# A recommendation tower on one core: first fields and hand-overs ahead of the folding's waits, twelve look-ups, and z1's sums moved by DMA into three blocks

## The chip, the cores and the metric

The kernel runs on one core of a Trainium2 chip. The metric is the device time of one execution in microseconds. The kernel before took 165.54 us (median of three runs, 164.69 to 165.93); the profiled execution took 166.01 us.

## The reference

A batch of 512 samples has 26 categorical fields. Each field's id picks a row of 32 numbers from that field's table, so `e` is 512 x 26 x 32. Two compressed interaction layers are summed over the 32 embedding positions, joined with 16 dense inputs, and go through three dense layers.

```python
x1 = einsum('bik,bjk,hij->bhk', e, e, W1) + b1      # W1: 128 x 26 x 26
x2 = einsum('bik,bjk,hij->bhk', x1, e, W2) + b2     # W2: 128 x 128 x 26
z  = concat([x1, x2], axis=1).sum(axis=-1)          # 512 x 256
h  = relu(concat([z, dense_ctx], 1) @ W_top1 + b_top1)   # 272 -> 512
h  = relu(h @ W_top2 + b_top2)                           # 512 -> 256
y  = h @ W_top3                                          # 256 -> 1
```

All values are fp32.

## The kernel before

**The idea.** Both layers are polynomials in the fields: z1 is a sum over pairs of fields, z2 a sum over triples. The kernel folds W1 into W2 once (`fold_t`, then `fold`), sums pairs and triples of field values over the 32 positions for each sample, and multiplies the sums with the folded weights. Since order doesn't matter within a pair or a triple, symmetric weights are added together (the hand-overs) and only one of each is kept.

**Tiles and names.** The batch is four tiles of 128 samples. For a tile, `emb` holds the gathered rows, `emb_t` the same with the embedding position along partitions (one 32x32 block transposition per field, `place_fields`, L408), `pairs` the products of two fields, and `diag` the fields spread block-diagonally so that a matmul sums over the 32 positions of four samples at once. Pairs come in a LOW part (both fields among 0 to 13, 105 of them) and a HIGH part (both among 14 to 25, with the single fields and a constant). `make_triples` (L689) multiplies `pairs` with `diag` on TensorE: eight runs for LOW and eight for HIGH, four matmuls each; ScalarE copies each run from PSUM into `triples` (L840) and counts `tri_used`. A fp32 matmul shows as two passes in the profile, so the eight and eight runs are 128 passes. `make_z` then forms z2 with 44 matmuls (88 passes, L704) and z1 with six: two for the pairs that lie in LOW and HIGH (L709), and four (L714) for the 168 products of a high and a low field. Those lie in `triples` as 12 partitions of 14 rows, and ScalarE first stacks them into four partition groups (`stack`, L849, four copies).

**The start.** GpSimd issues one gather (an indirect DMA, L316) per tile and field, in order: 104 in all, less 10. The 10 are looked up: four small tables are loaded whole, VectorE makes a one-hot matrix from the ids (`make_one_hot`, L481 and L484), TensorE multiplies it with the tables (L653), ScalarE copies the result into `found` (which takes the place of W2), and VectorE masks and sums it (`look_up`). Meanwhile W1 is transposed for z1 (L605), and W2 is folded, field by field, in the order 14 to 25, 5 to 13, 0 to 4 (L631), ScalarE copying each result out and counting `fold_used`. VectorE works through an order written out by hand: memsets, W1's sums, one-hot, waits for 12 folded fields, then middle fields, four hand-overs, the LOW pairs of tile 0 (`multiply_low(0)`), and the remaining hand-overs, each behind a wait on `fold_used`; then `place_fields` for fields 14 to 25, base and HIGH pairs, and the HIGH hand-overs. TensorE transposes the folded weights (L639) when `added` says so. Between VectorE's long operations stand memsets of one column (`let_pool_read`, L371), during which GpSimd can get at SBUF.

**The loop.** For tile n TensorE does `make_z`, the first layer, then tile n+1's triples between the pieces of the other layers. The first LOW triples of tile n+1 wait for `diag_ready`, which VectorE gives when all 26 fields of that tile are in place. TensorE, ScalarE and VectorE run in their own order and meet by semaphores. SyncE only loads weights ahead of the loop and stores the output behind it; its copies go out in the order of the code.

## Time and profile before

| | |
|---|---|
| median of three runs | 165.54 us (164.69 to 165.93) |
| profiled execution | 166.01 us, span 164.2 us |
| TensorE matmul busy | 153.4 us, 93% of the span |
| VectorE busy | 101.5 us, 62% |
| GpSimd busy | 96.2 us, 59% |
| ScalarE busy | 84.0 us, 51% |
| mean granted TensorE clock | 0.969 |

Busy time of TensorE is modelled from the starts of its instructions, so 93% says that it had work at nearly all times, not that it ran at its peak. The rows below give starts in us from the span's beginning. "x128" is a count of instructions that a line merges. What stands in brackets in a row is the time for which the engine was idle before it, and what ended that.

### The profile page before, as it was taken

The numbers are of one execution on the slowest core, as the hardware profiler recorded it, in microseconds if no ns is written. First come the engines' busy times: TensorE is split into PE (matmuls) and PEld (weight loads), VectorE is DVE, ScalarE is ACT, GpSimd is POOL, SyncE is SP. The second block draws the span as 40 slices with busy tenths as digits, with TensorE's granted clock in tenths as the row PEclk, the third lists the DMA queues.
The fourth block names the chain that finished last, engine by engine and source line by source line (L and its number), as shares of the span: only waits on it lengthen the run. The fifth ranks groups of instructions, "written<-read, shape, count | busy, mean of one in ns | idle before, by whom it ended". The sixth has DMA issues, their size and how long they took to land.

```text
span 164.2 us, 3816 instructions
## 1 busy us (share of the span) xinstructions
PE 153.4 (93%) x1310; PEld 148.5 (90%) x1310; DVE 101.5 (62%) x619; ACT 84.0 (51%) x237; POOL 96.2 (59%) x103
## 2 busy tenths in 40 slices
PE   6699999836999999999999999999999999999984
PEld 6689999625999999999999999999999999999983
DVE  4632839999999999799598379407927960000010
ACT  5569988784646770144576014456701355680111
POOL 6777877777777777777777777777775000000000
PEclk9999999985599999999999999999999999999999
DMA  5978620010100000010110010001001000000000
GB/s 108 379 170 203 193 81 12 12 16 12 20 12 14 16 12 12 12 20 12 12 20 12 12 16 12 12 12 16 11 13 15 0 0 0 0 0 0 4 0 0
DMA packets 5674, 6.09 MB, mean 37 GB/s; under 512 B 2218, under 2 KB 4734, under 8 KB 5660
## 3 DMA queue, kind: packets, MB, share of 16 engines
q1 hardware_dynamic: 2556, 4.31, 8.1%
q0 software_dynamic: 3040, 1.55, 7.1%
q8 instruction: 6, 0.10, 0.2%
q14 instruction: 8, 0.07, 0.1%
q10 hardware_dynamic: 64, 0.07, 0.1%
HBM read 5.91 MB, written 0.00 MB: 36 GB/s over the span
## 4 chain that ended last, share of the span: by engine, by line
PE 73%; POOL 9%; issue 8%; DVE 5%; DMA 3%; ACT 1%
PE tri_ps L689 32%; PE z_ps L704 24%; POOL emb L316 9%; PE h_ps L733 7%; PE h_ps L749 4%; PE h_ps L714 2%; DMA emb<-in_tbl,idx 2%; DVE fold_t L453 2%; DVE emb_t L408 1%; DMA idx<-in_ids 1%; PE y_ps L759 1%; PE h_ps L709 1%; PE tri_ps L733 1%; DVE pairs L378 1%; DVE diag L275 1%
## 5 line engine op out<-in xcount | busy, mean ns | idle before, releaser
L316 POOL DMA_INDIRECT emb<-in_tbl,idx x94 | 94.5, 1006 | 28.9 <-issue 28.3
L689 PE MATMUL tri_ps<-diag,pairs 128*112 128x108 f32 (+1 forms) x512 | 53.1, 266 | 0.8 <-ACT diag L275 0.8
L689 PEld LDWEIGHTS tri_ps<-diag,pairs 128*112 128x112 f32 (+1 forms) x512 | 52.0, 181 | 1.9 <-issue 1.9
L840 ACT COPY triples<-tri_ps 112x352 f32<-112x352 f32 (+1 forms) x64 | 31.1, 486 | 18.2 <-PE tri_ps L689 17.9
L704 PE MATMUL z_ps<-triples,fold 106*128 106x128 f32 (+1 forms) x352 | 40.0, 275 | 0.0
L704 PEld LDWEIGHTS z_ps<-triples,fold 106*128 106x128 f32 (+1 forms) x352 | 39.6, 192 | 0.0
L378 DVE TENSOR_TENSOR pairs<-emb_t 128x384 f32<-128x384 f32 (+13 forms) x108 | 35.7, 398 | 0.2
L408 DVE STREAM_TRANSPOSE emb_t<-emb 128x448 f32<-128x448 f32 (+3 forms) x16 | 9.4, 589 | 21.9 <-DMA emb<-in_tbl,idx 12.0
L587 DVE TENSOR_SCALAR h_sb<-tri_ps,vec_sb 128x128 f32<-128x128 f32 x2 | 0.6, 347 | 24.8 <-PE tri_ps L733 24.8
L275 DVE COPY diag<-emb_t 32x256 f32<-32x256 f32 (+3 forms) x54 | 15.2, 282 | 0.9
L856 ACT ACTIVATE z_sb<-z_ps,b2x 128x128 f32<-128x128 f32 x4 | 1.5, 367 | 27.8 <-PE z_ps L704 27.8
L371 DVE MEMSET gap<- 128x1 f32 x219 | 12.9, 59 | 0.4
L631 PE MATMUL tri_ps<-w1s,w_sb 128*128 128x184 f32 x52 | 12.6, 324 | 0.0
L631 PE MATMUL tri_ps<-w1c,w_sb 128*128 128x168 f32 x52 | 11.7, 306 | 0.0
L453 DVE TENSOR_TENSOR fold_t<-fold_t,cross 128x84 f32<-128x84 f32 (+23 forms) x50 | 11.4, 293 | 0.0
L865 ACT ACTIVATE h_sb<-h_ps,vec_sb 128x128 f32<-128x128 f32 x14 | 4.0, 367 | 11.2 <-PE h_ps L733 8.4
L849 ACT COPY stacked<-triples 12x512 f32<-12x512 f32 (+1 forms) x16 | 9.0, 563 | 0.3
L631 PEld LDWEIGHTS tri_ps<-w1c,w_sb 128*128 128x128 f32 x52 | 9.0, 190 | 0.0
L830 ACT COPY cross<-tri_ps 128x168 f32<-128x168 f32 x26 | 8.4, 324 | 0.0
L631 PEld LDWEIGHTS tri_ps<-w1s,w_sb 128*128 128x128 f32 x52 | 8.4, 191 | 0.0
L749 PE MATMUL h_ps<-h_sb,wt_sb 128*128 128x128 f32 x56 | 7.5, 278 | 0.5 <-ACT h_sb L865 0.5
L733 PE MATMUL h_ps<-z_sb,wt_sb 128*128 128x128 f32 x56 | 7.5, 282 | 0.0
(101 smaller groups left out, 155.3 us busy)
## 6 DMA issues: line engine op xcount, KB each, us to landing
emb<-in_tbl,idx POOLq DMA_INDIRECT x94, 2.4
wt_sb<-in_W_top SPq DMA_DIRECT2D x2, 512.0 KB, 9.3
w_sb<-in_L_rec_W SPq DMA_DIRECT2D x1, 768.0 KB, 5.6
triples<-in_late_ids SPq DMA_DIRECT2D x1, 625.0 KB
w_sb<-in_L_rec_W SPq DMA_DIRECT2D x1, 576.0 KB, 7.0
triples<-in_tbl SPq DMA_DIRECT2D x4, 125.0 KB
w_sb<-in_L_rec_W SPq DMA_DIRECT2D x1, 338.0 KB, 4.2
w_sb<-in_L_rec_W SPq DMA_DIRECT2D x1, 320.0 KB, 7.8
```

The source lines that it names most:

```text
L275: last = copy(diag[rows, :, g, first:stop], emb_t[rows, :, first:stop])
L316: nc.gpsimd.indirect_dma_start(out=emb[:, t, col:col + EMB], out_offset=None, in_=tables[f], in_offset=bass.IndirectOffsetOnAxis(ap=idx[:, ...
L371: nc.vector.memset(gap[:, at:at + 1], 0.0)
L378: last = nc.vector.tensor_tensor(pairs[:, :, at:at + n_i], emb_t[:, :, i:i + n_i], emb_t[:, :, j:j + 1].broadcast_to([P, SLOTS, n_i]), ALU ...
L408: nc.vector.transpose(emb_t[:, :, first:stop].rearrange("p s f -> p f s"), emb[:, n, first * EMB:stop * EMB].rearrange("p (f k) -> p f k", ...
L453: return nc.vector.tensor_tensor(dst, dst, source, ALU.add)
L631: last = nc.tensor.matmul(tri_ps[:, bank, at:at + weights.shape[1]], w2_sb[:, l, :], weights, start=True, stop=True)
L689: last = nc.tensor.matmul(tri_ps[0:ROWS[t], run % BANKS, q * width:(q + 1) * width], pairs[:, s, START[t]:START[t + 1]], diag[:, s, :, :]. ...
L704: last = nc.tensor.matmul(z_ps[:, 0:P], fold[0:ROWS[t], t, l, :], triples[0:ROWS[t], t, l, :], start=(t == LOW and l == FROM[t]), stop=(t ...
L733: last = nc.tensor.matmul(bank[:, cols], weight, x, start=(part == 0 and first), stop=(part == 2), skip_group_check=True)
L749: last = nc.tensor.matmul(bank[:, m * P:(m + 1) * P], wt2_sb[:, c, m * P:(m + 1) * P], h1_sb[:, c, :], start=(c == 0 and (m == 0 or shared ...
L840: nc.scalar.copy(dst[:, :, r * width:(r + 1) * width], tri_ps[0:ROWS[t], run % BANKS, 0:width * THIRD].rearrange("p (b l) -> p l b", l=THI ...
```

## The change

Four things are changed.

1. The gathers of tile 0's fields 0 to 6 count on a semaphore of their own, and VectorE transposes and multiplies these fields (`multiply_first(range(0, 7))`) ahead of its wait for the first 12 folded fields. Hand-overs 4 to 8 of the low order are made ahead of fields 7 to 13; behind them come fields 7 to 13, and then the remaining hand-overs. A product of more than 10 fields is made in two halves, with a memset between, in every tile.
2. Twelve units are looked up in place of ten, so 92 gathers remain. The one-hot comes from `(id xor first row) < 8` in integers, two tensor_scalars without a memset between them. The ids for it are loaded right behind the first piece of W2. The sixth bank of results is `h2_ps`, and the third group of low transpositions waits for it.
3. z1's weights are kept in one line and transposed as three blocks of 128, 126 and 98 rows. SyncE moves the 352 sums by five DMAs from `triples` into `summed`, laid out alike, and z1 takes three matmuls. ScalarE's `stack` and VectorE's `w1q` copies and their clearing are gone.
4. Smaller: the order of `added` and the constants that go with it.

```diff
-QUAD = P // 4
-STACKS = -(-N_LOW // 4)
+CROSS_FIELDS = [range(0, 5), range(5, N_HIGH)]
+LOW_FIRST = P - FOLDED_HIGH
+Z1_ROWS = [P, SUMMED[LOW] - LOW_FIRST + len(CROSS_FIELDS[0]) * N_LOW, len(CROSS_FIELDS[1]) * N_LOW]
+Z1_MOVES = 5
...
-EARLY, MOST = 4, 12
+EARLY, MOST = 4, 9
+HALF = 7
+LONGEST = 10
...
-LOOKED_UP = [(1, 4), (1, 6), (1, 10), (1, 11), (2, 4), (2, 6), (2, 10), (3, 4), (3, 6), (3, 10)]
+LOOKED_UP = [(1, 4), (1, 6), (1, 10), (1, 11), (2, 4), (2, 6), (2, 10), (2, 11),
+             (3, 4), (3, 6), (3, 10), (3, 11)]
...
             for i, (first, stop) in enumerate(W2_PIECES):
                 sp.dma_start(w2_sb[:, first:stop, :], w2[:, first:stop, :]).then_inc(w2_in[i], 16)
-            sp.dma_start(late_idx, late_ids.broadcast_to([TABLE_PARTS, looked * P])).then_inc(late_ids_in, 16)
+                if i == 0:
+                    sp.dma_start(late_idx, late_ids.broadcast_to([TABLE_PARTS, looked * P])).then_inc(late_ids_in, 16)
...
+            def move(rows, k, to, values):
+
+                sp.dma_start(summed[to:to + rows, k, :], values).then_inc(summed_in, 16)
+
+            for n in range(TILES):
+                low, high = triples[:, LOW, ONE, :], triples[:, HIGH, ONE, :]
+                if n:
+                    sp.wait_ge(z_ready, 2 * n)
+                sp.wait_ge(tri_used, 2 * RUNS * n + RUNS)
+                move(LOW_FIRST, 0, FOLDED_HIGH, low[0:LOW_FIRST, :])
+                move(SUMMED[LOW] - LOW_FIRST, 1, 0, low[LOW_FIRST:SUMMED[LOW], :])
+                sp.wait_ge(tri_used, 2 * RUNS * (n + 1))
+                move(FOLDED_HIGH, 0, 0, high[N_HIGH:SUMMED[HIGH], :])
+                for k, c in enumerate(CROSS_FIELDS, 1):
+                    move(len(c) * N_LOW, k, Z1_ROWS[k] - len(c) * N_LOW,
+                         triples[c.start:c.stop, HIGH, 0:N_LOW, :])
...
-            nc.vector.memset(w1q[:], 0.0).then_inc(cleared, 1)
...
-            nc.vector.memset(stacked[:], 0.0).then_inc(zeroed, 1)
...
-            for q in range(4):
-                m = len(range(q, N_LOW, 4))
-                last = nc.vector.tensor_copy(w1q[:, 0:m, q, 0:N_HIGH],
-                                             w1c[:, :, q:N_LOW:4].rearrange("h c m -> h m c"))
...
-                    last = nc.vector.tensor_tensor(
-                        pairs[:, :, at:at + n_i], emb_t[:, :, i:i + n_i],
-                        emb_t[:, :, j:j + 1].broadcast_to([P, SLOTS, n_i]), ALU.mult)
+                    halves = 2 if n_i > LONGEST else 1
+                    for half in range(halves):
+                        if half:
+                            let_pool_read()
+                        slots = slice(half * SLOTS // halves, (half + 1) * SLOTS // halves)
+                        last = nc.vector.tensor_tensor(
+                            pairs[:, slots, at:at + n_i], emb_t[:, slots, i:i + n_i],
+                            emb_t[:, slots, j:j + 1].broadcast_to([P, SLOTS // halves, n_i]), ALU.mult)
...
+            def multiply_first(fields):
+
+                first, stop = fields[0], fields[-1] + 1
+                dve.wait_ge(half_in if first == 0 else emb_in[0][0], 16 * (stop - first))
+                nc.vector.transpose(emb_t[:, :, first:stop].rearrange("p s f -> p f s"),
+                                    emb[:, 0, first * EMB:stop * EMB].rearrange("p (f k) -> p f k", k=EMB)).then_inc(
+                                        half_ready if first == 0 else emb_ready, 1)
+                dve.wait_ge(half_ready, 1)
+                if first:
+                    dve.wait_ge(emb_ready, 1)
+                return multiply_pairs(fields)
...
-                nc.vector.tensor_scalar(not_below, late_idx, first_row_f[:, 0:1], None, ALU.is_ge).then_inc(below_made, 1)
-                dve.wait_ge(below_made, 1)
-                let_pool_read()
-                nc.vector.scalar_tensor_tensor(one_hot, late_idx, first_row_f[:, 1:2], not_below,
-                                               ALU.is_lt, ALU.mult).then_inc(one_hot_made, 1)
+                nc.vector.tensor_scalar(distance, late_idx, first_row[:, 0:1], None, ALU.bitwise_xor).then_inc(distance_made, 1)
+                dve.wait_ge(distance_made, 1)
+                nc.vector.tensor_scalar(one_hot, distance, STEPS, None, ALU.is_lt).then_inc(one_hot_made, 1)
...
             make_one_hot()
+            multiply_first(range(0, HALF))
             dve.wait_ge(fold_used, N_HIGH)
...
             dve.wait_ge(fold_used, N_HIGH + EARLY)
-            cross_as_higher(low_order[:EARLY]).then_inc(added, 1)
-            multiply_low(0)
+            cross_as_higher(low_order[:EARLY])
             dve.wait_ge(fold_used, N_HIGH + MOST)
-            cross_as_higher(low_order[EARLY:MOST])
+            cross_as_higher(low_order[EARLY:MOST]).then_inc(added, 1)
+            multiply_first(range(HALF, SPLIT)).then_inc(pairs_ready, 1)
...
-                for t in (LOW, HIGH):
-                    nc.tensor.matmul(z1_ps, w1p[0:SUMMED[t], t, :], triples[0:SUMMED[t], t, ONE, :],
-                                     start=(t == LOW), stop=False)
-
-                pe.wait_ge(stack_made, n + 1)
-                for m in range(STACKS):
-                    last = nc.tensor.matmul(z1_ps, w1x[:, m, :], stacked[:, m, :],
-                                            start=False, stop=(m == STACKS - 1))
+
+                pe.wait_ge(summed_in, n * (16 * Z1_MOVES) + 16 * Z1_MOVES)
+                for k, rows in enumerate(Z1_ROWS):
+                    last = nc.tensor.matmul(z1_ps, w1z[0:rows, k, :], summed[0:rows, k, :],
+                                            start=(k == 0), stop=(k == len(Z1_ROWS) - 1))
```

## Rows read from the trace of the kernel before

**Rows 1.** the chain of waits in order of time: start us, us, what

```profile
40.45 0.25 DVE emb_t L408
...
40.99 0.26 ACT diag L275
...
41.38 14.56 PE tri_ps L689 x128
...
67.30 0.45 PE h_ps L709 x4
67.74 0.89 PE h_ps L714 x8
...
77.17 9.30 PE tri_ps L689 x96
86.46 9.84 PE z_ps L704 x88
```

**Rows 2.** VectorE in order of time: start us, us, line, operation, [idle before]

```profile
15.18 0.89 DVE L481 TENSOR_SCALAR triples<-triples,first_row_f 125x1280 f32<-125x1280 int32 x1 [5.41 <-DMA triples<-in_late_ids]
16.11 1.55 DVE L484 SCALAR_TENSOR_TENSOR triples<-triples,first_row_f 125x1280 f32<-125x1280 int32 x1
...
24.77 1.07 DVE L408 STREAM_TRANSPOSE emb_t<-emb 128x448 f32<-128x448 f32 x1 [2.93 <-DMA emb<-in_tbl,idx]
...
29.99 0.62 DVE L378 TENSOR_TENSOR pairs<-emb_t 128x448 f32<-128x448 f32 x1
...
30.54 0.28 DVE L453 TENSOR_TENSOR fold_t<-fold_t,cross 128x120 f32<-128x120 f32 x1
...
37.65 0.66 DVE L408 STREAM_TRANSPOSE emb_t<-emb 128x256 f32<-128x256 f32 x1
```

**Rows 3.** the tile `emb`: duration ns min/median/max, first and last start

```profile
L316 POOL DMA_INDIRECT emb<-in_tbl,idx x94: 940/944/1984, 3.3 to 125.2; - x94
```

**Rows 4.** GpSimd in order of time, four of the 94 gathers

```profile
14.86 1.33 POOL L316 DMA_INDIRECT emb<-in_tbl,idx  x1 [0.30 <-issue]
16.49 1.98 POOL L316 DMA_INDIRECT emb<-in_tbl,idx  x1 [0.30 <-issue]
...
36.72 1.11 POOL L316 DMA_INDIRECT emb<-in_tbl,idx  x1 [0.30 <-issue]
...
65.60 0.97 POOL L316 DMA_INDIRECT emb<-in_tbl,idx  x1 [0.30 <-issue]
```

**Rows 5.** the DMA issues, KB each, median us from issue to landing

```profile
emb<-in_tbl,idx POOLq DMA_INDIRECT x94, 2.4
wt_sb<-in_W_top SPq DMA_DIRECT2D x2, 512.0 KB, 9.3
...
idx<-in_ids SPq DMA_DIRECT2D x1, 52.0 KB, 2.3
```

**Rows 6.** part 2 of the page, 40 slices of 4.1 us

```profile
PEclk9999999985599999999999999999999999999999
...
GB/s 108 379 170 203 193 81 12 12 16 12 20 12 14 16 12 12 12 20 12 12 20 12 12 16 12 12 12 16 11 13 15 0 0 0 0 0 0 4 0 0
```

**Rows 7.** TensorE in order of time, tiles 0, 1 and 3

```profile
34.78 0.62 PE L639 MATMUL z_ps<-ident,fold_t 128*112 128x128 f32 x4 [2.50 <-DVE fold_t L453]
...
71.54 1.73 PE L689 MATMUL tri_ps<-diag,pairs 128*112 128x108 f32 x16
...
129.56 1.73 PE L689 MATMUL tri_ps<-diag,pairs 128*112 128x108 f32 x16
```

**Rows 8.** ScalarE in order of time, end of tile 1

```profile
86.50 0.52 ACT L840 COPY triples<-tri_ps 106x432 f32<-106x432 f32 x1 [0.23 <-PE tri_ps L689]
87.05 2.29 ACT L849 COPY stacked<-triples 12x512 f32<-12x512 f32 x4
```

**Rows 9.** VectorE, the last diag copies of tiles 1 and 3

```profile
68.37 0.92 DVE L275 COPY diag<-emb_t 32x32 f32<-32x32 f32 x4
...
127.94 0.80 DVE L275 COPY diag<-emb_t 32x32 f32<-32x32 f32 x4
```

More of the change, by code:

```diff
@@ L138, in build @@
         ident = sb("ident", [P, P])
-        w1s = sb("w1s", [H, sum(SUMMED)])
-        w1c = sb("w1c", [H, N_HIGH, N_LOW])
+        w1_line = sb("w1_line", [H, sum(SUMMED) + N_HIGH * N_LOW])
+        w1s = w1_line[:, 0:sum(SUMMED)]
+        w1c = w1_line[:, sum(SUMMED):sum(SUMMED) + N_HIGH * N_LOW].rearrange("h (c i) -> h c i", i=N_LOW)
         w1b = sb("w1b", [H, N_LOW - BASE, N_LOW])
         w1m = sb("w1m", [H, MIDDLE, N_ABOVE])
-        w1q = sb("w1q", [H, STACKS, 4, QUAD])
-        w1p = sb("w1p", [P, 2, H])
-        w1x = sb("w1x", [P, STACKS, H])
+        w1z = sb("w1z", [P, len(Z1_ROWS), H])
         fold_t = [sb(f"fold_t{t}", [H, FIELDS - FROM[t], ROWS[t]]) for t in (LOW, HIGH)]
@@ L177, in build @@
         start_up = triples[0:TABLE_PARTS].rearrange("p t l s -> p (t l s)")
-        IDX_AT, BELOW_ROW_AT, HOT_AT, TABLE_AT = (i * looked * P for i in range(4))
+        IDX_AT, DISTANCE_AT, HOT_AT, TABLE_AT = (i * looked * P for i in range(4))
         in_tables = len(TABLE_FIELDS)
         late_idx = start_up[:, IDX_AT:IDX_AT + looked * P].bitcast(int32)
-        not_below = start_up[:, BELOW_ROW_AT:BELOW_ROW_AT + looked * P]
+        distance = start_up[:, DISTANCE_AT:DISTANCE_AT + looked * P].bitcast(int32)
         one_hot = start_up[:, HOT_AT:HOT_AT + looked * P]
@@ L218, in build @@
         emb_ready = sem("emb_ready")
+        half_in, half_ready = sem("half_in"), sem("half_ready")
         diag_ready = sem("diag_ready")
@@ L249, in found_bank @@
         def found_bank(b):
-            return tri_ps[:, b, :] if b < BANKS else y_ps[:]
-        W1S_BANK, W1Q_BANK = range(2)
+            return tri_ps[:, b, :] if b < BANKS else [y_ps, h2_ps][b - BANKS]
+        W1_BANK = 0
         FOLD_BANK = 2
@@ L317, in _ @@
                             out=emb[:, t, col:col + EMB], out_offset=None, in_=tables[f],
-                            in_offset=bass.IndirectOffsetOnAxis(ap=idx[:, i:i + 1], axis=0)).then_inc(emb_in[t][part], 16)
+                            in_offset=bass.IndirectOffsetOnAxis(ap=idx[:, i:i + 1], axis=0)).then_inc(
+                                half_in if t == 0 and f < HALF else emb_in[t][part], 16)
         @block.vector
@@ L333, in _ @@
             nc.vector.memset(fold_t[HIGH][:, BASE:FIELDS, SUMMED[HIGH]:ROWS[HIGH]], 0.0)
-            nc.vector.memset(fold_t[HIGH][:, :, 0:N_HIGH], 0.0)
-            nc.vector.memset(stacked[:], 0.0).then_inc(zeroed, 1)
+            nc.vector.memset(fold_t[HIGH][:, :, 0:N_HIGH], 0.0).then_inc(zeroed, 1)
             dve.wait_ge(w1_in, 16)
@@ L357, in _ @@
             last.then_inc(w1s_made, 1)
-            dve.wait_ge(w1c_made, 1)
-            dve.wait_ge(cleared, 1)
-            for q in range(4):
-                m = len(range(q, N_LOW, 4))
-                last = nc.vector.tensor_copy(w1q[:, 0:m, q, 0:N_HIGH],
-                                             w1c[:, :, q:N_LOW:4].rearrange("h c m -> h m c"))
-            last.then_inc(w1c_made, 1)
             free_gap = iter(range(GAPS))
@@ L613, in _ @@
             pe.wait_ge(biases_made, 1)
-            transpose_w1(W1S_BANK, [w1s[:, W1_AT[t]:W1_AT[t] + SUMMED[t]] for t in (LOW, HIGH)])
-            pe.wait_ge(w1c_made, 2)
-            transpose_w1(W1Q_BANK, [w1q[:, m, :, :].rearrange("h q c -> h (q c)") for m in range(STACKS)])
+            pe.wait_ge(w1c_made, 1)
+            transpose_w1(W1_BANK, [w1_line[:, N_HIGH + sum(Z1_ROWS[:k]):N_HIGH + sum(Z1_ROWS[:k + 1])]
+                                   for k in range(len(Z1_ROWS))])
             for n_l, l in enumerate(FOLD_ORDER):
@@ L626, in _ @@
                     pe.wait_ge(fold_used, n_l - BANKS + 1)
-                elif bank < FOLD_BANK:
-                    pe.wait_ge(w1_used, bank + 1)
+                elif bank == W1_BANK:
+                    pe.wait_ge(w1_used, 1)
                 for at, weights in parts_of(l):
@@ L805, in _ @@
             act.wait_ge(w1_ps, 1)
-            for t in (LOW, HIGH):
-                last = nc.scalar.copy(w1p[0:SUMMED[t], t, :], tri_ps[0:SUMMED[t], W1S_BANK, t * H:(t + 1) * H])
+            for k, rows in enumerate(Z1_ROWS):
+                last = nc.scalar.copy(w1z[0:rows, k, :], tri_ps[0:rows, W1_BANK, k * H:(k + 1) * H])
             last.then_inc(w1_used, 1)
-            act.wait_ge(w1_ps, 2)
-            nc.scalar.copy(w1x[:].rearrange("p m h -> p (m h)"),
-                           tri_ps[:, W1Q_BANK, 0:STACKS * H]).then_inc(w1_used, 1)
             for n_l, l in enumerate(FOLD_ORDER):
@@ L842, in copy_triples @@
                                        "p (b l) -> p l b", l=THIRD)[:, FROM[t]:THIRD, :]).then_inc(tri_used, 1)
-            def stack(n):
-                act.wait_ge(tri_used, n * (2 * RUNS) + 2 * RUNS)
-                for q in range(4):
-                    m = len(range(q, N_LOW, 4))
-                    last = nc.scalar.copy(stacked[QUAD * q:QUAD * q + N_HIGH, 0:m, :],
-                                          triples[0:N_HIGH, HIGH, q:N_LOW:4, :])
-                last.then_inc(stack_made, 1)
             def copy_z(n):
@@ L910, in _ @@
                                tower_ps[g][0:ROWS[HIGH], 0:(b - a) * H]).then_inc(high_used, 1)
-            act.wait_ge(zeroed, 1)
-            stack(0)
             with act.Fori(0, TILES - 1) as n:
```

19 lines of the change are left out of this document (9 added, 10 removed).

## The prediction

> **What bounds the kernel now.** I read the chain of waits first, then each engine in order of time, then the clock line of the page. The chain [rows 1] is on TensorE without a break from 41.38 us, where the first product of pairs and fields begins, to the end. In each of four tiles it does 128 of those products, 88 passes of z, then six matmuls of z1 (four passes at 67.30 us, eight at 67.74), then the tower. Nothing that another engine does matters there unless TensorE comes to wait for it. So there are two questions: when can TensorE start, and how much does it do after that?
>
> The start is held by the last fields of tile 0. VectorE works without idling from 24.77 us to 40.45 us [rows 1, 2]; its transposition of the last field at 40.45 leads to ScalarE's diag copy at 40.99 and to TensorE at 41.38, 0.93 us in all. The gather of that last field was issued at 36.72 us and ran 1.11 us, 0.17 over the usual 0.94 [rows 3, 4]. A gather lands 2.4 us after its issue [rows 5], so this one about 36.72 + 0.17 + 2.4 = 39.3 us. VectorE was 1.15 us later than that. **The gathers are the next bound, right behind VectorE.**
>
> The third thing is the clock [rows 6]: full speed, falling in the ninth of the 40 slices (4.1 us each), half in the next two, full after. It fell after TensorE stood idle for 2.50 us ahead of 34.78 [rows 7]. The first 128 products took 14.56 us; later ones take 9.30 us per 96 [rows 1], 12.4 per 128. The dip costs 2.2 us on the path.
>
> **The change, part by part.**
>
> *VectorE's front.* The products of fields 0 to 13 are 14 instructions of 1 to 14 fields, 105 in all. They come right behind the transposition that began at 24.77; the last starts at 29.99 and the hand-overs at 30.54 [rows 2]. So 14 take 4.7 us and the longest 0.55, which gives 0.033 us a field and 0.08 fixed, memset included. The first seven (28 fields) now go ahead of the folding's waits: 7 x 0.08 + 28 x 0.033 = 1.5 us, and with them about half of the 1.07 us transposition. Five hand-overs (look-up order 4 to 8, about 0.23 us each from start to start) also move ahead. VectorE stood idle 2.93 us before 24.77 and 5.41 before 15.18, so both moves go into idle time. What comes back is splitting the products of more than 10 fields: four more instructions in the low part, three in the high, 0.08 us each, 0.6 us per tile. After 24.77: -0.5 (transposition), -1.5 (products), -1.15 (hand-overs), +0.3: about 2.8 us less, so VectorE reaches the next fields' transposition at 34.8 in place of 37.65.
>
> *What is late next.* Those fields (14 to 21) have landed by then (four gathers before 36.72, plus 2.4), but field 24 lands about 37.9 (one gather before 36.72, plus 2.4), field 25 at 39.3. Of 2.8 us only 1.15 is taken: TensorE starts at 39.29 + 0.93 = 40.22 instead of 41.38. **Term 1: -1.15 us.** It takes 1.6 us more of VectorE trouble to undo it.
>
> *The one-hot.* Now one tensor_scalar of 1280 columns, 0.89 us, and one scalar_tensor_tensor, 1.55 us. The gathers that ran beside them, at 14.86 and 16.49, took 1.33 and 1.98 us: 0.39 and 1.04 over 0.94, so 1.43 us of delay for every later gather [rows 2, 4]. After: two tensor_scalars of 1536 columns. Nearest row, 0.89 x 1.2 = 1.06 us each; slowest, 1.55 x 1.2 = 1.86. Their delay to the gathers lies between nothing (-1.43) and both durations (2.1, so +0.7). Shorter splits and the clearing and w1q copies that go (about 2 us of small work before 10 us) can only help the gathers. I take -0.2, as the two pieces resemble the 0.89 us one that cost 0.39 but nothing lets a gather in between. **Term 2: -0.2.** The late ids are now issued ahead of two pieces of W2 and are 750 KB, not 625: VectorE waited for them until 15.18, and should now stop waiting near 13. The second piece of W2 is wanted only after twelve folded fields, some 7 us after folding begins, an estimate.
> The trace shows that 1.33 and 1.98 stand beside those two instructions. The Trainium skill (SBUF — State Buffer, section Who interferes with whom) says that a single-source VectorE instruction in its two-port mode shuts GpSimd out for its whole length. By that rule both new instructions block, the delay is the +0.7 end, and the sum would be 0.9 us smaller.
>
> *TensorE's front* loses four transpositions (w1q) and gets one more w1 block, and does 24 look-up passes for 20; it was through with them at 32.28 (34.78 - 2.50) and stays near that. The low fold's transpositions then find VectorE's sums ready and should end near 37, an estimate. ScalarE has one more bank to copy out. Some three idle microseconds of TensorE before 40.0 cover all of it: zero, and if that cover went, about 1 us.
>
> *z1.* 0.45 + 0.89 = 1.34 us for six matmuls [rows 1]; three cost 0.67. **Term 3: -0.67 in each of four tiles, -2.68.** ScalarE's four stacking copies, 2.3 us from 87.05 on [rows 8], go; it was waiting for z then, so zero.
>
> *The moves.* SyncE issues two copies per tile after the low triples and three after the high ones; its queue holds nothing else until the output. The last high triples are written at 87.02 (86.50 + 0.52) [rows 8]; z1 is wanted when the 88 passes of z from 86.46 on end, at 96.30 [rows 1]. Cover 9.3 us. I allow 0.5 us for each of the three issues, then the landing. No row copies SBUF to SBUF. Nearest: the id load, 52 KB in many short pieces, 2.3 us; furthest, 9.3 us for 512 KB [rows 5]. I take 2.3 to 4 us, so everything lands by about 92.5: zero. It becomes visible when the landing passes 7.8 us.
>
> *Twelve look-ups* take one gather each from tiles 2 and 3, 1.25 us apiece. VectorE works on them in the stretch behind tile 1's pairs; with gathers as the bound it waits for tile 2's fields there anyway.
>
> **Does TensorE overtake the gathers?** It needs each tile's last diag copy. Tile 1: last gather issued at 65.60, copies ready at 68.37 + 0.92 = 69.29; TensorE asked at 71.54 and will ask at 71.54 - 1.15 - 0.67 = 69.7. Tile 3: ready at 127.94 + 0.80 = 128.74, less two gathers 126.2; TensorE asks at 129.56 - 1.15 - 2.01 = 126.4 [rows 4, 7, 9]. Term 2 moves both sides. Room: 0.4 us and 0.2 us. So nothing is lost, but nothing more can be won either: this bound caps the gain at 4.2 us plus whatever term 2 exceeds 0.2.
>
> **Sum.** -1.15 - 0.2 - 2.68 = -4.03 us. The profiled execution took 166.01 us (span 164.2), so 161.98; the median of the runs is 0.47 lower, which gives **161.5 us**.
>
> **Rivals.**
> 1. *The clock* (15%). With its sums early, TensorE's idle time gathers in one stretch of about 3 us just before its start, in place of shorter ones earlier. For a dip: the 2.50 us sufficed. If the half clock then reaches 1.2 us further into the products than now (4.4 us of them now), it costs 0.6 us: 162.1. If it vanishes, 2.2 us come free, but the gathers hold tile 1, and the cap gives 161.3.
> 2. *The gathers slow down* (17%). They average (125.2 - 3.3)/93 = 1.31 us apart [rows 3] against 1.25 for undisturbed ones (0.94 and 0.30 of issue), some 6 us of delay in all. VectorE gets two more look-ups and 0.6 us of splits a tile. If delay grew by half, 3 us, less the 0.2 us of room, TensorE would wait 2.8 us: 164.3. With only the one-hot's +0.7 end: 162.4. Against it: the extra work is short pieces with a memset between.
> 3. *The moves come late* (5%), the slower side. z1 waits on the slowest of five copies. For it: 79 rows is an odd shape, and the 125-row loads after 8 us moved 170 GB/s where 128-row ones had moved 379 [rows 6]. With the 9.3 us landing, each of tiles 1 to 3 waits 1.5 us, tile 0 nothing: 166. From 9.6 us on the kernel is slower by over 1%; at 11 us, 3 x 3.2 + 1.7 = 11.3 us lost, 172.8. Against it: 40 KB. The Trainium skill (DMA: Bandwidth & Descriptors, section on why a DMA increments its semaphore by 16) states that such a copy uses the largest number of engines up to 16 that divides the rows: five for 125, one for 79. The 170 GB/s agrees with few engines.
> 4. *It doesn't act* (5%): something in the front (late W2, the half gather) eats term 1, and TensorE's z1 saving is lost to a wait for diag: about 164.5.
>
> The forecast itself holds 58%. A measurement here can tell about 1% (1.65 us) from nothing: faster 0.85 (the forecast, the clock cases and the mild two thirds of rival 2), same 0.10, slower 0.05. The range, 160.6 to 163.7, takes in term 2's ends, both clock cases and the mild half of rival 2.
>
> **What would show it.** TensorE's first product at about 40.0; the last transposition of tile 0 waiting for a gather, not queued behind VectorE; three z1 matmuls of 0.67 us with no idle before them; tiles 28.3 us apart instead of 29.0; the last gather issued near 122.5. Idle ahead of z1 means rival 3; idle ahead of a tile's first product means rival 2 or a vanished dip; gathers over 1.5 us between 12 and 16 us mean the +0.7 end.

## The result and the profile after

The changed kernel took **161.22 us** (median of four runs, 161.05 to 161.62) beside 165.40 for the kernel before (164.69 to 165.93). The ratio is 0.974, with a 95% interval of 0.970 to 0.978. The forecast was 161.5, in a range of 160.6 to 163.7. The profiled execution took 161.62 us against the 161.98 worked out for it, and its span is 159.8 us against 164.2.

First the page of the kernel after: its span, the busy times, and the line of TensorE's granted clock.

```profile
span 159.8 us, 3831 instructions
PE 150.2 (94%) x1287; PEld 145.8 (91%) x1287; DVE 105.1 (66%) x676; ACT 75.0 (47%) x222; POOL 92.6 (58%) x101
PEclk9999999999689999999999999999999999999999
```

VectorE is busier by 3.6 us (more look-ups and more split products) and ScalarE has 9.0 us less to do, while the time fell by 4, so their busy times do not tell of it. The clock line answers to the one in [rows 6]. There the clock was below full in three slices (8, 5, 5 tenths); here it is in two (6, 8).

Next the chain of waits of the kernel after (start, us, what), which answers to [rows 1].

```profile
40.15 14.11 PE tri_ps L720 x128
55.78 9.83 PE z_ps L735 x88
65.61 0.67 PE h_ps L742 x6
...
74.81 9.30 PE tri_ps L720 x96
84.11 9.84 PE z_ps L735 x88
93.95 0.67 PE h_ps L742 x6
```

Everything can be set against [rows 1]. The products start at 40.15 in place of 41.38: 1.23 us. The first 128 take 14.11 us in place of 14.56: 0.45 us, the shorter dip of the clock. z1 is one piece of 0.67 us (three matmuls, six passes) where it was 0.45 + 0.89: 0.67 us in each of four tiles, 2.68. The passes of z and the products of later tiles cost what they did. 1.23 + 0.45 + 2.68 = 4.36 of the 4.4 us by which the span fell. From 65.61 to 93.95, one tile takes 28.34 us.

The front, as VectorE's timeline has it (start, us, engine, line, operation, tiles and shapes, and in brackets the idle time before it and what ended that). It answers to [rows 2].

```profile
15.20 1.02 DVE L509 TENSOR_SCALAR triples<-triples,first_row 125x1536 int32<-125x1536 int32 x1 [5.66 <-DMA triples<-in_late_ids]
16.25 0.96 DVE L511 TENSOR_SCALAR triples<-triples 125x1536 f32<-125x1536 int32 x1
17.13 0.63 DVE L456 STREAM_TRANSPOSE emb_t<-emb 128x224 f32<-128x224 f32 x1
25.96 0.62 DVE L456 STREAM_TRANSPOSE emb_t<-emb 128x224 f32<-128x224 f32 x1 [1.48 <-DMA emb<-in_tbl,idx]
36.32 0.69 DVE L426 STREAM_TRANSPOSE emb_t<-emb 128x256 f32<-128x256 f32 x1
39.06 0.24 DVE L426 STREAM_TRANSPOSE emb_t<-emb 128x32 f32<-128x32 f32 x1
```

The ids for the one-hot are there at 15.20, as late as before, not near 13. Fields 7 to 13 are waited for until 25.96. The transposition of fields 14 to 21 is at 36.32, where I had 34.8, and the last one at 39.06 runs without a wait.

GpSimd's timeline, and from the view of the tile `emb` all gathers together (shortest, median and longest duration in ns, first and last start). These answer to [rows 3, 4].

```profile
14.81 1.52 POOL L338 DMA_INDIRECT emb<-in_tbl,idx  x1 [0.31 <-issue]
16.64 1.39 POOL L338 DMA_INDIRECT emb<-in_tbl,idx  x1 [0.31 <-issue]
36.17 1.06 POOL L338 DMA_INDIRECT emb<-in_tbl,idx  x1 [0.30 <-issue]
L338 POOL DMA_INDIRECT emb<-in_tbl,idx x92: 941/946/1523, 3.4 to 121.1; - x92
```

The two gathers beside the one-hot lose 0.58 and 0.45 us over 0.94, together 1.03 where it was 1.43. The last gather of tile 0 is issued 0.55 us earlier than in [rows 4], and its landing, 36.17 + 0.12 + 2.4 = 38.7, comes 0.4 us ahead of the transposition at 39.06 (an estimate with the median landing). So VectorE was still the later of the two, by little.

TensorE's timeline around its start and tile 1, and the last diag copies of the tiles on VectorE, for [rows 7, 9].

```profile
40.15 1.10 PE L720 MATMUL tri_ps<-diag,pairs 128*112 128x108 f32 x9 [2.17 <-ACT diag L279]
65.44 0.83 PE L742 MATMUL h_ps<-summed,w1z 128*128 128x128 f32 x6
69.18 1.73 PE L720 MATMUL tri_ps<-diag,pairs 128*112 128x108 f32 x16
67.62 0.94 DVE L279 COPY diag<-emb_t 32x32 f32<-32x32 f32 x4
95.88 0.94 DVE L279 COPY diag<-emb_t 32x32 f32<-32x32 f32 x4
123.92 0.80 DVE L279 COPY diag<-emb_t 32x32 f32<-32x32 f32 x4
```

z1's matmuls and tile 1's products have no brackets: TensorE did not idle before them. Tile 1's fields were ready at 67.62 + 0.94 = 68.56 and asked for at 69.18, so 0.6 us was left; for tile 2 it was 0.7 (97.52 less 96.82), for tile 3 1.1 (125.86 less 124.72).

### The profile page after: what moved, and what is told of

It is laid out like the page before. It is cut to its first block, busy times and chain, and to the rows that moved or that the text cites. A ratio compares the mean times of both kernels' runs of the same rounds, so it can differ in the third digit from the quotient of the medians.

```text
span 159.8 us, 3831 instructions
## 1 busy us (share of the span) xinstructions
PE 150.2 (94%) x1287; PEld 145.8 (91%) x1287; DVE 105.1 (66%) x676; ACT 75.0 (47%) x222; POOL 92.6 (58%) x101
## 4 chain that ended last, share of the span: by engine, by line
PE 73%; POOL 9%; issue 7%; DVE 5%; DMA 5%; ACT 1%; DVEq 0%
PE tri_ps L720 32%; PE z_ps L735 25%; POOL emb L338 9%; PE h_ps L761 7%; PE h_ps L777 4%; DMA emb<-in_tbl,idx 3%; DVE fold_t L483 2%; PE h_ps L742 2%; DMA idx<-in_ids 1%; PE y_ps L787 1%; PE tri_ps L761 1%; DVE emb_t L426 1%; DVE pairs L396 1%; DVE diag L279 1%; PE tri_ps L777 1%
## 5 line engine op out<-in xcount | busy, mean ns | idle before, releaser
L338 POOL DMA_INDIRECT emb<-in_tbl,idx x92 | 91.0, 989 | 28.4 <-issue 27.7
L735 PEld LDWEIGHTS z_ps<-triples,fold 106*128 106x128 f32 (+1 forms) x352 | 39.6, 192 | 0.0
L396 DVE TENSOR_TENSOR pairs<-emb_t 128x192 f32<-128x192 f32 (+11 forms) x136 | 38.2, 348 | 0.2
L657 PE MATMUL tri_ps<-w_line,w_sb 128*128 128x184 f32 (+1 forms) x104 | 17.0, 315 | 0.0
L279 DVE COPY diag<-emb_t 32x256 f32<-32x256 f32 (+3 forms) x54 | 16.1, 298 | 0.9
L426 DVE STREAM_TRANSPOSE emb_t<-emb 128x256 f32<-128x256 f32 (+3 forms) x15 | 8.4, 557 | 12.0 <-DMA emb<-in_tbl,idx 6.1
L657 PEld LDWEIGHTS tri_ps<-w_line,w_sb 128*128 128x128 f32 x104 | 15.7, 190 | 0.0
L384 DVE MEMSET gap<- 128x1 f32 x248 | 14.6, 59 | 0.6
L627 PE MATMUL y_ps<-ident 128*128 128x128 f32 x32 | 6.6, 400 | 1.5 <-POOL ident L324 1.5
L627 PEld LDWEIGHTS y_ps<-ident 128*128 128x128 f32 x32 | 6.4, 311 | 1.5 <-POOL ident L324 1.5
L777 PEld LDWEIGHTS h_ps<-h_sb,wt_sb 128*128 128x128 f32 x56 | 6.8, 192 | 0.6 <-ACT h_sb L880 0.6
```

Of the source, the lines that this page charges most:

```text
L279: last = copy(diag[rows, :, g, first:stop], emb_t[rows, :, first:stop])
L338: nc.gpsimd.indirect_dma_start(out=emb[:, t, col:col + EMB], out_offset=None, in_=tables[f], in_offset=bass.IndirectOffsetOnAxis(ap=idx[:, ...
L384: nc.vector.memset(gap[:, at:at + 1], 0.0)
L396: last = nc.vector.tensor_tensor(pairs[:, slots, at:at + n_i], emb_t[:, slots, i:i + n_i], emb_t[:, slots, j:j + 1].broadcast_to([P, SLOTS ...
L627: nc.tensor.matmul(y_ps[:, 0:P], ident[:], ident[:], start=True, stop=True)
L657: last = nc.tensor.matmul(tri_ps[:, bank, at:at + weights.shape[1]], w2_sb[:, l, :], weights, start=True, stop=True)
```

## The experiments

Unless stated otherwise each kernel is the changed one with one edit. "Start" is TensorE's first product of pairs and fields in the profiled execution, "last gather" its issue. The experiments ran in three groups, in which the kernel before took 165.7, 166.0 and 165.3 us (medians); each ratio is to the kernel before of its own group.

| kernel | median (us) | ratio to before, 95% | start | last gather |
|---|---|---|---|---|
| after | 161.22 | 0.974 (0.970 to 0.978) | 40.15 | 121.1 |
| z1_only (on the kernel before) | 164.66 | 0.993 (0.990 to 0.996) | 41.47 | 125.4 |
| old_z1 | 164.31 | 0.990 (0.986 to 0.994) | 40.05 | 121.0 |
| ten_lookups | 162.69 | 0.983 (0.978 to 0.988) | 39.67 | 123.3 |
| low_late | 163.84 | 0.988 (0.980 to 0.996) | 43.08 | 120.3 |
| landing_probe | 161.93, one run | | 40.54 | 121.4 |
| moves_x4 | 190.26, one run | | 39.70 | 120.4 |
| ids_old_place | 161.21 | 0.972 (0.964 to 0.979) | 39.51 | 120.9 |
| top_late | 160.98 | 0.972 (0.964 to 0.979) | 39.21 | 120.8 |
| no_split | 161.43 | 0.975 (0.969 to 0.981) | 39.53 | 121.9 |
| old_onehot | 162.00 | 0.979 (0.974 to 0.984) | 40.34 | 121.5 |
| thirteen | 160.84 | 0.973 (0.969 to 0.978) | 40.05 | 119.9 |
| thirteen_warm | 161.79 | 0.976 (0.973 to 0.980) | 41.08 | 120.9 |

The theory: the gain is an earlier start plus a shorter z1, and the gathers cap it. The rivals: the parts simply add up; the gathers played no part; the moves were close to being late.

**z1 alone, and the front alone.** The first puts the moves and the three matmuls into the kernel before, the second puts the six matmuls and ScalarE's stacking back into the changed one.

```diff
-                for t in (LOW, HIGH):
-                    nc.tensor.matmul(z1_ps, ...)
-                ...
+                pe.wait_ge(summed_in, n * (16 * Z1_MOVES) + 16 * Z1_MOVES)
+                for k, rows in enumerate(Z1_ROWS):
+                    last = nc.tensor.matmul(z1_ps, w1z[0:rows, k, :], summed[0:rows, k, :],
+                                            start=(k == 0), stop=(k == len(Z1_ROWS) - 1))
```

> The kernel before with the moves and the three z1 matmuls alone; front, splits and ten look-ups stay as they were. If the terms of the sum simply add, 165.4 - 2.7 = 162.7 us. If the gathers are the bound that I named, TensorE comes to tile 3 at 129.56 - 2.01 = 127.55 us while the diag copies are ready at 128.74: it can only win the 1.0 us up to there (less some 0.1) and z1's 0.67 us behind it, 1.5 us in all, so 163.9 us, with an idle of about 1.2 us ahead of tile 3's first product.

> The changed kernel with z1 as before: stacking on ScalarE, six matmuls, w1q and its clearing. If z1 is worth 0.67 us in each of four tiles, 161.2 + 2.7 = 163.9 us. If part of that gain was eaten by waits for gathers in the changed kernel, less: 163.4. No idle ahead of any tile in either case.

z1 alone gained 1.0 us (165.69 to 164.66; 1.5 had been expected), where four times 0.67 is 2.68. TensorE's timeline of that kernel shows where the rest went:

```profile
129.15 1.82 PE L696 MATMUL tri_ps<-diag,pairs 128*112 128x108 f32 x16 [1.17 <-DVE diag L276]
```

It idles 1.17 us ahead of tile 3's products, waiting for the last fields, and its chain is GpSimd's gathers to 56%. The front and the look-ups alone gained 1.4 us, their 1.33 us of start. Together the parts gained 4.2, and alone 1.0 + 1.4 = 2.4: on top of the new front and twelve look-ups z1 is worth about its full size (the ratios 0.990 and 0.974 differ by 1.6%, 2.6 us). The clock is mixed into that figure. The four executions of old_z1 at full clock took 162.96 to 163.47 us against 161.05 to 161.31 for the changed kernel's three, so z1 is worth some 2.0 us there; the six with a dip took 164.30 to 164.87 against 161.62. The parts do not simply add up: what z1 lacks alone is what the gathers take, and the next kernel shows the look-ups' share of that.

**Ten look-ups.**

```diff
-LOOKED_UP = [(1, 4), (1, 6), (1, 10), (1, 11), (2, 4), (2, 6), (2, 10), (2, 11),
-             (3, 4), (3, 6), (3, 10), (3, 11)]
+LOOKED_UP = [(1, 4), (1, 6), (1, 10), (1, 11), (2, 4), (2, 6), (2, 10),
+             (3, 4), (3, 6), (3, 10)]
```

> The changed kernel with ten look-ups, so 94 gathers. Theory (gathers bound): the last gather is issued about 2.5 us later, tile 3 is ready near 127.2 instead of 124.8 us and TensorE, which asks at 125.9, waits 1.3 us: 162.5 us; tile 2 waits little. Rival: TensorE alone sets the pace and the look-ups are worth nothing: 161.2.

162.69, near the forecast of the gather bound (162.5). Its profiled execution had hardly a dip of the clock, and TensorE waits at every tile, not mainly at tile 3 as expected:

```profile
68.14 1.82 PE L720 MATMUL tri_ps<-diag,pairs 128*112 128x108 f32 x16 [0.90 <-DVE diag L279]
97.68 1.82 PE L720 MATMUL tri_ps<-diag,pairs 128*112 128x108 f32 x16 [0.95 <-DVE diag L279]
126.90 1.82 PE L720 MATMUL tri_ps<-diag,pairs 128*112 128x108 f32 x16 [0.62 <-DVE diag L279]
```

The wait at tile 1, whose look-ups are the same in both kernels, comes of TensorE asking earlier (68.14 less 0.90, against 69.18). Those at tiles 2 and 3 are the look-ups': tile 3's fields are ready at 125.97 + 0.80 = 126.77, 2.05 us later than in the changed kernel. So the two extra look-ups carry some 1.5 us of the gain.

**The low fields at their old place.** All of fields 0 to 13 go behind the first hand-overs again.

```diff
-            multiply_first(range(0, HALF))
...
-EARLY, MOST = 4, 9
+EARLY, MOST = 4, 12
...
+            multiply_low(0)
```

> The changed kernel with the fourteen first fields transposed and multiplied in one piece at their old place, and eight hand-overs instead of five behind them. Theory: VectorE is late again at the last field of tile 0, TensorE starts 1.2 us or more later (41.4 or later instead of 40.15) and all of it shows, since TensorE is later than the gathers in every tile: 162.5 us or more. Rival: the gathers of tiles 1 to 3 set the end whatever the start, then at most 0.5 us is lost: 161.7.

Start 43.08, that is 2.9 us later than after, and even later than before (41.38). The time varied (162.75 to 165.12), but all four runs are above after's. VectorE waited 4.40 us for a gather and began its one transposition of fields 0 to 13 at 25.83, 1.06 us later than in [rows 2]:

```profile
25.83 1.06 DVE L426 STREAM_TRANSPOSE emb_t<-emb 128x448 f32<-128x448 f32 x1 [4.40 <-DMA emb<-in_tbl,idx]
```

Moving the front was thus worth 2.9 us in its new surroundings, of which about 1.1 us pays for what the new order of the loads took away.

**Probing the landing of the moves.** ScalarE reads `summed` as soon as it may, ahead of its copy of z.

```diff
+                act.wait_ge(summed_in, n * (16 * Z1_MOVES) + 16 * Z1_MOVES)
+                nc.scalar.copy(probe[:], summed[:, 0, 0:1])
```

> The changed kernel; ahead of reading z, ScalarE (idle there) waits for all five moves and copies one column of the sums into a spare tile, so its row shows when the moves have landed. By the prediction (three issues, 2.3 to 4 us of landing; the issues now measured at 0.8 us each) the copy comes 4.5 to 6.5 us after the last high triples are written, 3 us or more ahead of z1. If the 79-row copy on few engines is slow, it comes after 8 us or later. The time stays at 161 to 161.6 us.

ScalarE's timeline, the last copy of the high triples of tile 1 and then the probe:

```profile
84.45 0.52 ACT L865 COPY triples<-tri_ps 106x432 f32<-106x432 f32 x1 [0.23 <-PE tri_ps L721]
89.60 0.19 ACT L872 COPY probe<-summed 128x1 f32<-128x1 f32 x1 [4.63 <-DMA summed<-triples]
```

All five moves have landed 4.63 us after the copy (4.66 and 4.59 us for the next tiles). z1's matmuls come about 9.3 us after it, so some 4.7 us are spare, and "the moves are late" is out. The issues took 0.80 us each by the median of the twenty (0.65 to 0.86), not 0.5.

**Four times the high moves.** Each is issued three more times, into spare memory, ahead of the real one.

```diff
+                for x in range(3):
+                    for k, (r, v) in enumerate(...):
+                        sp.dma_start(spare[0:r, x, k, :], v).then_inc(summed_in, 16)
```

> The changed kernel with each of the three high moves issued four times, the first three into spare tiles, and z1 waiting for all fourteen of a tile. Nine more issues at 0.8 us put the landing 7.2 us later, about 12.5 us after the high triples, against a cover of 9.3 us: TensorE should idle about 3 us ahead of z1 in tiles 1 to 3 and 1.5 us in tile 0, 10 to 11 us in all, near 172 us, and more where the clock falls in these pauses. If the cover is longer than I think, under 165 us.

190.26 us, some 29 above after, where about 172 was expected. TensorE's timeline ahead of z1:

```profile
103.98 1.43 PE L747 MATMUL h_ps<-summed,w1z 128*128 128x128 f32 x5 [4.30 <-DMA summed<-triples]
139.97 1.44 PE L747 MATMUL h_ps<-summed,w1z 128*128 128x128 f32 x5 [3.54 <-DMA summed<-triples]
175.05 1.65 PE L747 MATMUL h_ps<-summed,w1z 128*128 128x128 f32 x6 [3.51 <-DMA summed<-triples]
```

With 2.38 us in tile 0 the waits add up to 13.7 us. The rest goes with the clock, as the table by stretches shows (busy us of PE, PEld, DVE, ACT and POOL, then granted clock, DMA share, GB/s):

```profile
85.00:95.00 10.00, 10.00 (x100) 10.00 (x99) 8.79 (x43) 3.80 (x8) 7.87 (x8) 1.00 0.19 34
100.00:110.00 10.00, 6.02 (x25) 5.58 (x26) 4.41 (x24) 0.35 (x2) 7.56 (x9) 0.60 0.14 28
110.00:120.00 10.00, 10.00 (x87) 9.62 (x86) 0.00 (x0) 4.88 (x14) 7.56 (x9) 0.89 0.09 13
```

From 100 to 110 us, where about 4 us are the pause, the mean granted clock is 0.60 and TensorE gets 25 passes done in the 6.02 us that it is busy, against 100 in 10 us before. From 104 to 112 the granted clock is 0.50, its lower level of 1.2 GHz. After the other three pauses, the one of 2.38 us too, the clock line of that kernel's page falls as well. In this one execution late moves therefore cost about twice their wait: the rival was unlikely, but I had priced it too low.

**The late ids behind W2 again.**

```diff
-                if i == 0:
-                    sp.dma_start(late_idx, ...).then_inc(late_ids_in, 16)
+            sp.dma_start(late_idx, ...).then_inc(late_ids_in, 16)
```

> The changed kernel with the late ids loaded behind all of W2 as before. In the changed kernel they landed at 15.2 us, no earlier than before, and the gather of field 13 landed at 25.9 instead of 24.8. If the order is at fault for that, field 13 lands near 24.8 again, VectorE is done earlier and TensorE starts at 39.6 instead of 40.15: 160.8 us. If it is the size (750 KB in place of 625), nothing moves there, the ids land near 16, and the time stays at 161.2.

The ids came at 15.55 against 15.20, so the new place bought 0.35 us, not 2. In exchange it delayed fields 7 to 13: their transposition is at 24.75 here with 0.24 us of waiting, against 25.96 with 1.48. SyncE's timelines say how, first the changed kernel's and then that of the kernel before:

```profile
3.80 10.73 SPq L294 DMA_DIRECT2D triples<-in_tbl  x4
14.57 0.89 SPq L296 DMA_DIRECT2D wt_sb<-in_W_top  x1
4.08 8.08 SPq L289 DMA_DIRECT2D triples<-in_tbl  x4
12.20 0.90 SPq L291 DMA_DIRECT2D wt_sb<-in_W_top  x1
```

The four table loads behind the ids take SyncE 2.65 us longer to issue, so W_top is loaded 2.4 us later, beside the gathers of fields 7 to 13. In ids_old_place they take 8.53 us, and W_top goes out at 12.66.

The start moved to 39.51, but the time stayed at 161.21: the theory on the order of the loads had the start right (39.6) and the time wrong (160.8). Tile 1's fields are ready at 67.61 + 0.92 = 68.53 here and at 68.56 in the changed kernel, so where the clock holds, an earlier start runs into them (argued from the two traces, both of executions with a dip).

**The loads of W_top held back** until the first 14 fields have landed.

```diff
+            sp.wait_ge(half_in, 16 * HALF)
+            sp.wait_ge(emb_in[0][0], 16 * (SPLIT - HALF))
             sp.dma_start(wt2_sb[:], wt2...
```

> The changed kernel with the loads of W_top1 and W_top2 (1 MB) held back until the fourteen first fields of tile 0 have landed. Theory: these loads slow the gathers beside them. Then field 13 lands 2.4 us after its issue, near 23.4 instead of 25.9 us, VectorE waits for it no more, TensorE starts when the last gather of tile 0 allows, 39.6 instead of 40.15: 160.7 us. Rival: the gathers are slow for another reason, field 13 stays near 25.9 and the time at 161.2.

Fields 7 to 13 are now transposed at 24.37 with no wait, so it was those loads of 512 KB each that had slowed the gathers. In the changed kernel 5.01 us passed from the last issue to its landing, in the kernel before 3.47, where no run held the loads back. The transposition of fields 7 to 13 and that of the last field of tile 0 on VectorE, the start, and tile 1 on TensorE:

```profile
24.37 0.61 DVE L458 STREAM_TRANSPOSE emb_t<-emb 128x224 f32<-128x224 f32 x1
38.28 0.24 DVE L428 STREAM_TRANSPOSE emb_t<-emb 128x32 f32<-128x32 f32 x1 [0.49 <-DMA emb<-in_tbl,idx]
39.21 2.97 PE L722 MATMUL tri_ps<-diag,pairs 128*112 128x108 f32 x28 [1.88 <-ACT diag L279]
68.37 1.82 PE L722 MATMUL tri_ps<-diag,pairs 128*112 128x108 f32 x16 [1.58 <-DVE diag L279]
```

Here is the picture that the prediction drew for the changed kernel: the last transposition waits for its gather. The start is 0.94 us earlier, the clock never falls in this execution (128 products in 12.49 us, 1.62 less), and of these 2.56 us tile 1 takes 1.58 back, as its fields are not there. The median is 160.98, 0.2 us below after, which can't be told from it.

**The splits, and the one-hot as it was.**

```diff
-LONGEST = 10
+LONGEST = 99
```

> The changed kernel with every pair product in one instruction. If the halves are there for the gathers' sake, gathers that meet a product of 12 to 14 fields (0.5 to 0.6 us) wait longer: the last of 92 is issued 0.5 us or more after 121.1. TensorE has 0.6 us of room ahead of tile 1 where the clock falls and none where it doesn't, so 161.3 to 161.8 us. If they only cost VectorE its 0.6 us a tile, the last gather stays at 121.1 and the time is 160.9 to 161.2.

```diff
-                nc.vector.tensor_scalar(distance, late_idx, first_row[:, 0:1], None, ALU.bitwise_xor)...
-                nc.vector.tensor_scalar(one_hot, distance, STEPS, None, ALU.is_lt)...
+                nc.vector.tensor_scalar(not_below, late_idx, first_row_f[:, 0:1], None, ALU.is_ge)...
+                let_pool_read()
+                nc.vector.scalar_tensor_tensor(one_hot, late_idx, first_row_f[:, 1:2], not_below,
+                                               ALU.is_lt, ALU.mult)...
```

> The changed kernel with the one-hot made as before (compare into one tensor, a memset of one column, then compare and multiply), for 1536 columns. In the changed kernel the two gathers beside the one-hot took 1.52 and 1.39 us, 1.03 us over the usual; before, with 1280 columns, 1.43 us over. Theory: the excess grows with the length of the instructions, so 1.4 to 1.7 us here, every later gather 0.4 to 0.7 us later, and 161.4 to 161.8 us. If the form matters little, the excess stays near 1.0 and the time at 161.2.

Without splits VectorE is 0.6 us earlier at the front, but the gathers run into its long products and end 0.8 us later (121.9): 161.43, no difference that can be told. GpSimd's and VectorE's timelines show two such meetings in tile 1:

```profile
57.99 1.27 POOL L338 DMA_INDIRECT emb<-in_tbl,idx  x1 [0.30 <-issue]
59.56 1.24 POOL L338 DMA_INDIRECT emb<-in_tbl,idx  x1 [0.30 <-issue]
57.92 0.52 DVE L396 TENSOR_TENSOR pairs<-emb_t 128x352 f32<-128x352 f32 x1
59.36 0.61 DVE L396 TENSOR_TENSOR pairs<-emb_t 128x448 f32<-128x448 f32 x1
```

With the old one-hot at 1536 columns the time is 162.00, 0.8 more; no run of the two kernels overlaps, though the intervals of their ratios do. GpSimd's and VectorE's timelines of that kernel:

```profile
14.72 1.57 POOL L339 DMA_INDIRECT emb<-in_tbl,idx  x1 [0.30 <-issue]
16.60 2.25 POOL L339 DMA_INDIRECT emb<-in_tbl,idx  x1 [0.30 <-issue]
15.16 1.02 DVE L512 TENSOR_SCALAR triples<-triples,first_row_f 125x1536 f32<-125x1536 int32 x1 [6.33 <-DMA triples<-in_late_ids]
16.22 1.81 DVE L515 SCALAR_TENSOR_TENSOR triples<-triples,first_row_f 125x1536 f32<-125x1536 int32 x1
```

The excess is 0.63 + 1.31 = 1.94 us, against 1.03 with the new form: 0.91 us. And the ends line up. The first gather ends at 16.29, 0.11 after VectorE's instruction (16.18); the second at 18.85, 0.82 after the next one (18.03). In the changed kernel the two distances are 0.11 and 0.82 again (16.33 against 16.22, 18.03 against 17.21). The kernel before has them as 0.12 and 0.81. The first gather did not stand still at once: it had run 0.39 us when VectorE began at 15.20, and 0.55 of its 0.94 would have been left, not 0.11. The rows fit this picture, which is an inference from them: a gather can be held at two points, 0.12 us into its work and 0.11 us before its end, each time until VectorE's instruction is over, and it runs on in between. The products without splits agree: held from 58.11 to 58.44 the first would take 1.27 us, held from 59.68 to 59.97 the second 1.23. The first of them was not held at its second point, though the product from 58.85 to 59.43 was running then, so the end of a gather seems to meet the one-hot's instructions only.

**Thirteen look-ups, and a warm TensorE.** top_late with field 15 of tile 1 looked up too, the kernel that these readings suggested; then the same with 8 and 9 spare matmuls in TensorE's pauses, to keep its clock.

```diff
-TABLE_FIELDS = [4, 6, 10, 11]
-LOOKED_UP = [(1, 4), (1, 6), (1, 10), (1, 11), (2, 4), ...
+TABLE_FIELDS = [4, 6, 10, 11, 15]
+LOOKED_UP = [(1, 4), (1, 6), (1, 10), (1, 11), (1, 15), (2, 4), ...
...
+                    keep_warm(8)
...
+            keep_warm(9, h2_ps)
```

> The kernel with the late loads of W_top1 and W_top2, and a thirteenth look-up: field 15 of tile 1, with its table. Theory: that kernel ran into the gathers of tile 1 (TensorE idle 1.58 us there, ready at 68.2). One gather less makes tile 1 ready near 67.3 (a little later by the longer one-hot) and every later tile 1.25 us earlier; TensorE asks near 67.0 where the clock holds, so about 1 us is won: 160.0 us. Where the clock falls it asks at 68.6 and wins nothing: 161.0. If the fifth table and the seventh bank delay the low transpositions or the look-ups of tile 1, up to 161.5.

> The same with eight and nine spare matmuls (128 by 128, results unused) in TensorE's two pauses ahead of tile 0's first product. If the pauses are what lets the clock fall, no profile or run shows a granted clock below full between 35 and 46 us, and the time is that of the kernel without them where its clock holds: 160.0 us. If the spare matmuls run over into the start of the products, 0.2 to 0.5 us is lost.

TensorE's timeline of thirteen, and ScalarE's last diag copies of tile 0:

```profile
37.29 0.65 PE L667 MATMUL z_ps<-ident,fold_t 128*112 128x128 f32 x4 [1.21 <-ACT fold L917]
40.05 2.19 PE L720 MATMUL tri_ps<-diag,pairs 128*112 128x108 f32 x20 [1.62 <-ACT diag L279]
68.06 1.82 PE L720 MATMUL tri_ps<-diag,pairs 128*112 128x108 f32 x16 [0.43 <-DVE diag L279]
37.92 1.99 ACT L279 COPY diag<-emb_t 32x256 f32<-32x256 f32 x6
```

The wait at tile 1 fell from 1.58 to 0.43 us, as meant, but the start went from 39.21 to 40.05. VectorE's last transposition is only 0.20 us later than in top_late (38.48 against 38.28). It is ScalarE that is late: with one more bank to copy out it works without a pause from 33.48 us, its last diag copies end at 39.91 against 39.06, and both the low transpositions (1.21 us) and the first product (1.62 us) wait for it. Six runs gave 160.41 to 162.20, median 160.84: the lowest median here, 0.8 above the 160.0 expected, and no more than level with the changed kernel by their intervals. With the spare matmuls every execution held the full clock (0.999 to 1.0), yet the start was at 41.08 and the time 161.79. There field 24 was waited for 1.00 us: its gather was issued 0.7 us later (35.47 against 34.76) and took 3.39 us to land. Why, the runs don't settle. The spare matmuls also ran right up to the first product, without idle time of TensorE before it, while the last diag copy ended at 40.56, so they may have held it up by some tenths of a us.

## Why the prediction was right, and where it was not

- **Term 1 and term 2, the start: right in sum, by another route.** Forecast 40.0, measured 40.15. That they lie so close is luck. The ids did not land near 13, and the loads of W_top, which I had not weighed at all, made the gathers of fields 7 to 13 late (5.0 us from the last issue to its landing in the chain; top_late removes the wait). That cost VectorE 1.5 us: it reached fields 14 to 21 at 36.32, not 34.8 (34.71 in top_late, where the wait is gone). The slack of 1.6 us that I had named ("more of VectorE trouble to undo it") was used up. So the sign "the last transposition waits for its gather" failed: VectorE was last by 0.4 us. Two errors, a VectorE later than foreseen and gathers ahead by 0.55 us, left the start where it had been put. Where the picture did hold, in top_late, the start was 39.21: by the mechanism that I described, the start's two terms were too small.
- **The one-hot's cost: inside its range, at twice the size.** I took -0.2; -0.4 was measured (1.03 for 1.43). Gathers were held until the VectorE instruction was over, in both forms of the one-hot. The Trainium skill (SBUF — State Buffer, Who interferes with whom) says of a VectorE instruction in its two-port mode that whichever engine issues first keeps the shared ports for the whole instruction and the other is blocked. The second gather agrees: issued at 16.64, with VectorE's instruction running since 16.25, it was held until 17.21. The first shows that the rule goes by a gather's parts: VectorE's instruction began 0.39 us after it, ran its full 1.02 us, and only the gather's last 0.11 us waited. What failed was my reading of the rule as both whole durations, 1.02 + 0.96 = 1.98 us: a gather loses only what is left of the instruction when it comes to a point at which it can be held. The rest of it, and the 0.3 us between two issues, run beside VectorE.
- **Term 3, z1: right.** 0.67 us in each tile, and nothing ahead of it. The issues were mis-sized (0.80 us each, not 0.5); the landing, 4.63 us after the last copy, lies between the 3.8 and 5.5 that I had allowed, and well in the cover of 9.3. By the Trainium skill (DMA: Bandwidth & Descriptors, Why a DMA increments its semaphore by 16 and not by 1) the move of 79 rows goes by one engine; no run shows its engines, but if so that is no harm here, since it too is in by 4.63 us.
- **The clock: mis-sized.** The sum left it alone and rival 1 saw it longer or gone. In the profiled execution the first 128 products took 0.45 us less and began 0.12 later than forecast (41.38 - 1.15 - 0.2 = 40.03); that makes 0.33 of the 0.36 us between 161.98 and 161.62. The other three runs of the changed kernel held the full clock throughout, with spans of 159.2 to 159.5: a dip that costs TensorE 14.11 - 12.49 = 1.6 us costs the kernel only 0.3 to 0.6. The median of 161.22 is thus a time at full clock, a case that rival 1 had put at 161.3, while my 161.5 was worked out for an execution with a dip. It fits the cap in rival 1, by which the gathers take back ahead of tile 1 what the clock gives: with 0.6 us of room there, 1.6 us would bring 0.6. No full-clock execution of the changed kernel has a trace; top_late's shows such a wait, 1.58 us.
- **The gathers as the next bound: right in kind.** z1_only, ten_lookups and top_late each show it by a wait in front of a tile. The room was 0.6, 0.7 and 1.1 us rather than 0.4 and 0.2, as the last gather was issued at 121.1, not 122.5. Rival 2 (gathers slower) went the other way: 92 of them from 3.4 to 121.1 are 1.29 us apart, against 1.31 before.
- **Rival 3, late moves: unlikely, rightly, but under-priced.** I counted the waits alone. moves_x4, one run, had 13.7 us of waits and lost 29 us.

## What to carry to other kernels

Ask of each saving which bound lies right behind it, and in how much room: here z1's 2.7 us were worth 1.0 alone and 2.6 with two more look-ups and an earlier front (2.0 where the clock held), so parts of one change have to be tried together as well as apart. A wait of some microseconds on TensorE is to be priced with the clock that follows it, and a load that nobody waits for can still be on the path through the gathers beside it. A gather of GpSimd that is held loses the rest of the VectorE instruction that is running. Splitting long products brought the last gather 0.8 us forward here, but no time that could be told.

## What the runs showed of the hardware

- The same program ran with and without a dip of TensorE's clock ahead of its main work (mean granted clock 0.989 in one execution, 1.0 in three), with pauses of about 2 us before. Pauses of 2.4 to 4.3 us ahead of z1 in moves_x4 were each followed by a stretch at a lower granted clock, 0.50 from 104 to 112 us after the longest.
- The last gather of fields 7 to 13 needed 5.0 us from issue to landing beside the loads of W_top (5.6 in low_late), against a median of 2.4. With the loads held back VectorE's wait for it, 1.48 us, was gone.
- A gather of 0.94 us took up to 2.25 us beside VectorE's one-hot, and 1.24 and 1.27 beside long products. In four kernels the ends line up with VectorE's: 0.11 or 0.12 us behind one instruction, 0.81 or 0.82 behind the next.
- A copy from SBUF to SBUF of 24 to 49 KB costs SyncE 0.8 us to issue, and three of them are in 4.6 us after the data they move were written.
- An id load of 750 KB issued earlier, ahead of two pieces of W2, arrived only 0.35 us earlier.
